# A graph layer's bias moved to ScalarE, and a degree count interleaved with another list's ranking and placement

### What does this kernel compute?

```python
# 3125 nodes x 256 channels; list A: 50000 edges sorted by dst; list B: 32768 edges among 2048 rows
def _pool_max(h, edge_src, edge_dst):
    pooled = jax.ops.segment_max(h[edge_src], edge_dst, num_segments=N)
    cnt = jax.ops.segment_sum(jnp.ones(...), edge_dst, num_segments=N)
    return jnp.where((cnt > 0)[:, None], pooled, 0)
...
h1 = relu(embeddings @ Wp1.T + bp1);  p1 = _pool_max(h1, edge_src, edge_dst)
x = relu(concat([embeddings, p1]) @ Wm1.T + bm1);  p2 = _pool_max(x, edge_src, edge_dst)
y2 = relu(concat([x, p2]) @ Wm2.T + bm2);  x = _layernorm(y2 + x, ln2_g, ln2_b)
p3 = _pool_max(x, edge_src, edge_dst)          # the third layer: x can be negative here
y3 = relu(concat([x, p3]) @ Wm3.T + bm3);  x = _layernorm(y3 + x, ln3_g, ln3_b)
# then graph attention over list B with dense experts, a mean-aggregating layer over list A, and a top-2 expert layer
```

### What was edited?

In the third layer ScalarE copies each step's PSUM products to one of two SBUF buffers, one tile at a time, with the tile's bias added (`lift`); TensorE's next use of the bank waits for that copy, and VectorE takes the maximum of four tiles with one instruction from the buffer. The separate block that counts list A's degrees is gone: its loads run in list B's stream count, 20 of its 40 half chunks in list B's ranking, behind the ranks, and the other 20 between the steps of list B's placement. Of the 45 scatters that the block carried, 6 go to the placement, 4 to the split and 35 to the third layer.

```diff
-SPREAD = {"place": 78, "count": 45, "split": 60, "rank": 33, "layer": 20}
+SPREAD = {"place": 84, "split": 64, "rank": 33, "layer": 20, "last": 35}
+COUNTED = 20
...
-            count_streams(nc, const, B)
-            rank_nodes(nc, const, B)
-            place_edges(nc, const, B, sorted_x, cleared)
-        count_degrees(nc, const, A, B)
+            counting = Degrees(nc, inner, const, A)
+            count_streams(nc, const, B, counting)
+            rank_nodes(nc, const, B, None, counting)
+            place_edges(nc, const, B, sorted_x, cleared, counting)
...
+    def build(self, dve, i):
+        L, rows, n, ramp = self.L, self.L.rows, self.L.HALF, self.const["ramp16"]
+        at = slice(i * n, (i + 1) * n)
+        if i >= 2:
+            dve.wait_ge(self.s_used, i - 1)
+        dve.tensor_tensor(self.oh_lo[0:rows, i % 2, :, :], ...lo_col..., ...ramp..., ALU.is_equal).then_inc(self.s_oh, 1)
+        dve.tensor_tensor(self.oh_hi[0:rows, i % 2, :, :], ...hi_col..., ...ramp..., ALU.is_equal).then_inc(self.s_oh, 1)
...
+    def count(self, pe, i):
+        rows = self.L.rows
+        if i == 0:
+            self.zero(True, False)
+        pe.wait_ge(self.s_oh, 2 * i + 2)
+        for j in range(self.L.HALF):
+            last = self.nc.tensor.matmul(self.counts[:, 0:NT], self.oh_lo[0:rows, i % 2, j, :], self.oh_hi[0:rows, i % 2, j, :],
+                                         start=False, stop=False, skip_group_check=True)
+        last.then_inc(self.s_used, 1)
...
 def place_edges
+        def due(j):
+            return COUNTED + (counting.halves - COUNTED) * max(0, j) // (STEPS - 2) if j < STEPS - 2 else counting.halves
...
                 last.then_inc(s_got, 1)
+                for i in range(due(j - 1), due(j)):
+                    counting.count(pe, i)
...
                 if j > 0:
                     pick(j - 1)
+                for i in range(due(j), due(j + 1)):
+                    counting.build(dve, i)
             pick(STEPS - 1)
+            counting.take(dve)
...
 def rank_nodes
                 chain.link(dve.tensor_copy(L.tile_f[:, :], L.tile_i[:, :]))
+                if counting is not None:
+                    for i in range(COUNTED):
+                        counting.build(dve, i)
+                    counting.compare(dve)
                 dve.wait_ge(L.s_rd, 16)
...
 def fused_layer
+    LIFTED = 2
...
+            def lift(c, g):
+                n = first_step(c, g)
+                t0, width = chunks[c]
+                act.wait_ge(s_mm, n + 1)
+                if n >= LIFTED:
+                    act.wait_ge(s_max, n - LIFTED + 1)
+                for j in range(width):
+                    last = act.activation(lifted[:, n % LIFTED, j, :], got[:, n % BANKS, j, :], ACT.Identity,
+                                          bias=empty[:, g, t0 + j:t0 + j + 1])
+                last.then_inc(s_lift, 1)
...
+                    if empty is not None:
+                        lift(c, g)
                     if c > 0:
                         layer(c - 1, g)
...
-                        pe.wait_ge(s_max, n - BANKS + 1)
+                        pe.wait_ge(s_max if empty is None else s_lift, n - BANKS + 1)
...
-                if empty is None:
-                    mine = acc[:, t0:t0 + width, :]
-                    dve.tensor_tensor(mine, got[:, n % BANKS, 0:width, :], mine, op).then_inc(s_max, 1)
-                else:
-                    for j in range(width):
-                        t = t0 + j
-                        last = dve.scalar_tensor_tensor(out=acc[:, t, :], in0=got[:, n % BANKS, j, :], scalar=empty[:, g, t:t + 1],
-                                                        in1=acc[:, t, :], op0=ALU.add, op1=op)
-                    last.then_inc(s_max, 1)
+                mine = acc[:, t0:t0 + width, :]
+                found = got[:, n % BANKS, 0:width, :] if empty is None else lifted[:, n % LIFTED, 0:width, :]
+                dve.tensor_tensor(mine, found, mine, op).then_inc(s_max, 1)
```

More of the change, by code:

```diff
@@ L282, in _ @@
                                                 in1=dst_col[0:rows, :], op0=ALU.mult, op1=ALU.add))
[L285 to L384, removed]
@@ L387, in count_streams, with __init__, clear, load @@
-def count_streams(nc, const, L):
+class Degrees:
+    def __init__(self, nc, ctx, const, L):
+        k = Kit(nc, ctx, L.name + "h")
+        self.nc, self.const, self.L = nc, const, L
+        self.halves = 2 * L.NCH
+        self.oh_lo = k.sb("oh_lo", [P, 2, L.HALF, P], BF16)
+        self.oh_hi = k.sb("oh_hi", [P, 2, L.HALF, NT], BF16)
+        self.per, self.part = L.edges // L.rows, L.edges // STEP // 100
+        self.here = k.sb("here", [P, self.per], I32)
+        self.next_ = k.sb("next_", [P, self.per], I32)
+        self.out_of_order = k.sb("out_of_order", [P, self.per])
+        self.wrong = k.sb("wrong", [P, 1])
+        self.wide = k.sb("wide", [P, self.part * STEP + SPAN], I32)
+        self.counts = k.ps("counts", [P, 512])
+        self.s_oh, self.s_used, self.s_done, self.s_list, self.s_seg, self.s_ch, self.s_big, self.s_wrong, self.s_tail = (
+            k.sem(n) for n in ("oh", "used", "done", "list", "seg", "ch", "big", "wrong", "tail"))
+    def clear(self, pool):
+        pool.memset(self.next_[:, :], 1 << 20).then_inc(self.s_big, 1)
+        pool.memset(self.wide[:, :], 0).then_inc(self.s_big, 1)
+        pool.memset(self.wrong[:, :], 0.0).then_inc(self.s_big, 1)
+    def load(self, sp):
+        L, per, part, here, next_, wide = self.L, self.per, self.part, self.here, self.next_, self.wide
+        dst, src, rows, edges, segments = L.dst, L.src, L.rows, L.edges, L.segments
+        whole, width = (rows - 1) * per, part * STEP
+        sp.dma_start(here[0:rows, :], dst.rearrange("(p n) -> p n", p=rows)).then_inc(self.s_list, 16)
+        sp.wait_ge(self.s_big, 3)
+        sp.dma_start(wide[0:100, 0:width], src.rearrange("(p n) -> p n", n=width)).then_inc(self.s_tail, 16)
+        sp.dma_start(wide[0:99, width:width + SPAN],
+                     src[width:edges].rearrange("(p n) -> p n", n=width)[:, 0:SPAN]).then_inc(self.s_tail, 16)
+        sp.dma_start(next_[0:rows - 1, :], dst[1:1 + whole].rearrange("(p n) -> p n", n=per)).then_inc(self.s_list, 16)
+        sp.dma_start(next_[rows - 1:rows, 0:per - 1], dst[1 + whole:edges].rearrange("(o n) -> o n", o=1)
+                     ).then_inc(self.s_list, 16)
+        sp.wait_ge(self.s_tail, 32)
+        begin = wide[0:100, 0:1]
+        sp.dma_start(segments.rearrange("(p r) n -> p r n", p=100),
+                     bass.AP(begin.tensor, begin.offset, [begin.ap[0], [STEP, part], [1, SPAN + STEP]])
+                     ).then_inc(self.s_seg, 16)
+        sp.wait_ge(self.s_list, 48)
+        sp.wait_ge(self.s_seg, 16)
+    def build(self, dve, i):
[3 more added lines that the diff above has]
+            dve.wait_ge(self.s_used, i - 1)
+        dve.tensor_tensor(self.oh_lo[0:rows, i % 2, :, :],
+                          L.lo_col[0:rows, at].rearrange("p (t o) -> p t o", o=1).to_broadcast([rows, n, P]),
+                          ramp[0:rows, :].rearrange("p (o n) -> p o n", o=1).to_broadcast([rows, n, P]),
+                          ALU.is_equal).then_inc(self.s_oh, 1)
+        dve.tensor_tensor(self.oh_hi[0:rows, i % 2, :, :],
+                          L.hi_col[0:rows, at].rearrange("p (t o) -> p t o", o=1).to_broadcast([rows, n, NT]),
+                          ramp[0:rows, 0:NT].rearrange("p (o n) -> p o n", o=1).to_broadcast([rows, n, NT]),
+                          ALU.is_equal).then_inc(self.s_oh, 1)
+    def compare(self, dve):
+        rows, chain = self.L.rows, Chain(dve, self.s_ch)
+        chain.link(dve.tensor_tensor(self.out_of_order[0:rows, :], self.here[0:rows, :], self.next_[0:rows, :], ALU.is_gt))
+        chain.link(dve.tensor_reduce(self.wrong[0:rows, :], self.out_of_order[0:rows, :], AX_X, ALU.add))
+        dve.sem_inc(self.s_wrong, 1)
+    def zero(self, start, stop):
+        zero16 = self.const["zero16"]
+        return self.nc.tensor.matmul(self.counts[:, 0:NT + 1], zero16[:, 0:P], zero16[:, 0:NT + 1], start=start, stop=stop,
+                                     skip_group_check=True)
+    def count(self, pe, i):
[7 more added lines that the diff above has]
+        last.then_inc(self.s_used, 1)
+    def close(self, pe):
+        pe.wait_ge(self.s_wrong, 1)
+        self.nc.tensor.matmul(self.counts[:, NT:NT + 1], self.const["ones"][:, :], self.wrong[:, :], start=False, stop=False,
+                              skip_group_check=True)
+        self.zero(False, True).then_inc(self.s_done, 1)
+    def take(self, dve):
+        dve.wait_ge(self.s_done, 1)
+        dve.tensor_copy(self.L.degree[:, :], self.counts[:, 0:NT]).then_inc(self.s_done, 1)
+        dve.tensor_copy(self.L.unsorted[:, :], self.counts[:, NT:NT + 1]).then_inc(self.s_done, 1)
+        dve.wait_ge(self.s_done, 3)
@@ L389, in count_streams @@
+def count_streams(nc, const, L, counting):
```

(23 more changed lines are left out.)

### What did one profiled run look like?

The page is one execution under the profiler, slowest core; times in us unless marked ns, Lnnn a source line. Parts: engine busy times, 40 slices in busy tenths (PEclk is TensorE's granted clock), DMA queues, the critical chain, the costliest instruction groups (busy, mean ns, idle before and its releaser), DMA issues. The chain is left out here.

```text
span 3187.4 us, 49964 instructions
## 1 busy us (share of the span) xinstructions
PE 2016.4 (63%) x15604; PEld 1742.5 (55%) x15612; DVE 1730.5 (54%) x4691; ACT 815.7 (26%) x1596; POOL 1752.0 (55%) x1862
## 2 busy tenths in 40 slices
PE   2174000449985998588785899980369995087940
PEld 1163000338874887466674788870358885076930
DVE  6368493457665877588985155554245663000135
ACT  0031000158663000011111266660341112033420
POOL 0376776547775777466551767676367750600046
PEclk9586555779997999789996799995689995599975
DMA  0123000257767555464443211011156560344222
GB/s 9 49 78 37 7 1 18 75 168 222 203 192 183 168 162 157 111 190 140 124 128 97 56 10 11 10 11 10 53 172 178 174 158 1 116 140 138 91 79 80
DMA packets 297144, 319.19 MB, mean 100 GB/s; under 512 B 90644, under 2 KB 260168, under 8 KB 296930
## 3 DMA queue, kind: packets, MB, share of 16 engines
q1 hardware_dynamic: 217106, 174.03, 18.3%
q0 software_dynamic: 71040, 134.50, 16.5%
q10 hardware_dynamic: 8784, 8.00, 0.8%
HBM read 245.78 MB, written 70.56 MB: 99 GB/s over the span
## 5 line engine op out<-in xcount | busy, mean ns | idle before, releaser
L1572 PE MATMUL mix_got<-mix_parts,mix_onehot 128*128 128x256 bf16 x5625 | 677.4, 281 | 117.9 <-issue 31.0
L1369 POOL DMA_INDIRECT mix_rows<-table,residue x549 | 546.8, 996 | 253.1 <-DVE acc L1636 132.2
L1572 PEld LDWEIGHTS mix_got<-mix_parts,mix_onehot 128*128 128x128 bf16 x5625 | 563.0, 101 | 218.6 <-issue 75.0
L2208 POOL DMA_INDIRECT att_rows<-gat_table,att_slots x304 | 286.9, 944 | 119.3 <-issue 87.1
L192 POOL DMA_INDIRECT slot_table_f<-src_f,slot_i_f x256 | 276.9, 1082 | 115.3 <-issue 77.1
L1620 DVE TENSOR_TENSOR acc<-mix_got,acc 128x1024 f32<-128x1024 f32 (+1 forms) x210 | 232.6, 1108 | 82.5 <-PE mix_got L1572 68.0
L1636 DVE TENSOR_TENSOR acc<-acc,mix_rows 128x256 f32<-128x256 f32 x549 | 229.0, 422 | 77.2 <-DMA mix_rows<-table,residue 48.0
L1369 POOL DMA_INDIRECT sage_rows<-table,residue x183 | 185.8, 1015 | 71.5 <-issue 38.8
L1564 PE MATMUL sage_got<-sage_parts,sage_onehot 128*128 128x256 bf16 x1875 | 219.0, 276 | 3.1 <-DVE sage_parts L1602 2.6
L1564 PEld LDWEIGHTS sage_got<-sage_parts,sage_onehot 128*128 128x128 bf16 x1875 | 185.6, 99 | 31.9 <-DVE sage_parts L1602 2.9
L2860 DVE TENSOR_TENSOR e_y<-e_down,e_b 128x256 f32<-128x256 f32 x59 | 25.0, 424 | 322.6 <-PE e_down L2816 322.6
(11 more groups left out here) (539 smaller groups left out, 3622.5 us busy)
## 6 DMA issues: line engine op xcount, KB each, us to landing
mix_onehot<-kept SPq DMA_DIRECT2D x350, 128.0 KB, 2.7
kept<-mix_onehot SPq DMA_DIRECT2D x175, 128.0 KB, 3.7
sage_onehot<-kept SPq DMA_DIRECT2D x175, 128.0 KB, 2.7
e_w<-in_L_ffn_w_dram SPq DMA_DIRECT2D x32, 512.0 KB, 4.5
mix_source<-chosen SPq DMA_DIRECT2D x90, 128.0 KB, 4.2
sorted_x<-zeros SPq DMA_DIRECT2D x8, 1152.0 KB
mix_rows<-table,residue POOLq DMA_INDIRECT x549, 3.3
e_rows<-sorted_x ACTq DMA_DIRECT2D x61, 128.0 KB
```

What stands on the lines that cost most here:

```text
L1369: pool.indirect_dma_start(rows[:, i % RING, :], None, table[:, :], bass.IndirectOffsetOnAxis(ap=slots[:, at:at + 1], axis=0)).then_inc(s_r ...
L1572: last = nc.tensor.matmul(got[:, b, j, :], onehot[:, u % UNITS, j * P:(j + 1) * P], parts[:, part, t, :], start=(m == 0 and part == 0), st ...
L2208: pool.indirect_dma_start(rows[:, r, :], None, gat_table[:, :], bass.IndirectOffsetOnAxis(ap=slots[:, quarter, s:s + 1], axis=0)).then_inc ...
```

### How fast was the old version?

| | |
|---|---|
| median of 3 runs | 3190.72 us (3186.76 to 3192.51) |
| profiled execution, its own time | 3189.12 us |
| its span | 3187.4 us |
| busy over the span: PE, DVE, ACT, POOL | 2016.4, 1730.5, 815.7, 1752.0 us |
| 147 to 271 us, placement of list B: PE, DVE, POOL | 86.44, 77.43, 74.78 us of 124 |
| 271 to 342 us, degree count of list A: PE, DVE, POOL | 17.94, 70.06, 58.66 us of 71 |
| 985 to 1320 us, most of the second layer: PE, DVE, ACT, POOL | 279.61, 246.38, 29.78, 236.03 us of 335 |
| 1340 to 1740 us, the third layer: PE, DVE, ACT, POOL | 292.39, 326.93, 49.01, 210.96 us of 400 |

### What did the forecast say?

VectorE was taken to bound the degree count and be the third layer's busiest engine, TensorE close behind. From 3190.7 us, 56 us for the count and 12 us for the third layer came off, giving 3122 us; range 3094 to 3152.

### Did it help?

The kernel now needs 0.51% less time.

The changed kernel takes 3173.63 us in the median of 5 runs (3170.62 to 3177.5), against 3190.06 us; the ratio is 0.9949, 95% interval 0.9934 to 0.9963. It is faster, clear of the noise, but by 16 us where 68 were forecast. The profiled execution took 3173.63 us and its span is 3171.9 us, 15.5 us less than before.

The account below looks back on a forecast made before the run.

Parts of the forecast that it names:

- The degree count block is worth about 75 us: List A's degree count, bound by VectorE: about 72 us for the block plus some 3 us for entering it, all on the path.
- Half of the builds cost nothing in the ranking: List B's ranking: the first 20 half chunks, 35 us, and the order comparison fit VectorE's 40.14 us wait at no cost.
- The placement grows by 19 us: List B's placement: 20 half chunks at 0.74 us each, 15 us together; matmuls and final copies bring that to about 19 us.
- Net 56 us from the count: Degree count moved into list B's stretches: 75 us gone less 19 us coming back, 56 us saved.
- The 35 scatters find room on GpSimd: Third layer: GpSimd takes the 35 scatters put there without added time.
- VectorE is the busiest engine of the third layer, so its 40 us less work are worth at most about 30 us of time: Third layer: VectorE busy 327 of 400 us, maxima falling 156 to 116 us; TensorE, 292 us busy, limits the gain.
- The copies take back over half of that gain, 18 of 30 us, and 12 are saved: Third layer: ScalarE's in-order lifts start late behind norm waits at some 37 places, taking over half the gain; 12 us saved.
- The third layer's sum: Third layer: at most about 30 us gained, over half taken back by late copies, 12 us saved.
- The strongest way to a slower kernel: Third layer: 37 places each hold VectorE and TensorE about 3.5 us, costing 130 us, kernel 3225 us; chance of slower 0.03.

### Why was the prediction wrong?

The main cause: moving the third layer's bias to ScalarE, forecast to save 12 us, cost 36. The layer, measured from the last maximum of the second layer to the first transpose behind the third, grew from 408.1 to 444.1 us, while the interleaved count saved some 54 us, close to the forecast. With the bias put back on VectorE and all else as changed, the kernel took 3132.73 us, 0.9811 of the time before, where the whole change takes 0.9949. With ScalarE's copies alone, in the kernel before, it took 3218.2 us, 1.0084. The forecast was 3122 us, and its range up to 3152 us did not hold the 3173.63 us.

- **The degree count block is worth about 75 us: right, a little low.** It was the builds of VectorE at 1.73 us each, in series with everything. 80.6 us are gone between the last slot of the placement and the split.
- **Half of the builds cost nothing in the ranking: wrong by 9.0 us.** They fit into VectorE's idle 40.14 us, with 13.27 us to spare at its end, but that wait was for GpSimd's scatters of the ranks, and beside the builds these came every 1.73 us instead of every 1.26 (19 of the 25 took 1.43 us instead of 0.96; 19 x 0.47 = 8.9 us). The idle time was taken to be free; the engine that ended it was slowed.
- **The placement grows by 19 us: too high.** It grew by 13.4 us, 0.67 us for each of the 20 half chunks; the 4 us put on top for matmuls and final copies did not show.
- **Net 56 us from the count: right, partly by luck.** It came to 58.2 us at the split, but from 80.6 - 9.0 - 13.4 and not 75 - 0 - 19: the loss that was not seen was made up by a block worth more and a placement that grew less than forecast. After a longer entry into the next ranking 53.7 us are left.
- **The 35 scatters find room on GpSimd: right alone, wrong beside the copies.** With the bias on VectorE the third layer's stretch is 407.8 us with the scatters and 408.1 without. With the copies it is 444.1 with them and 434.4 without, and with the copies put ahead of the norms 427.2 and 409.3.
- **VectorE is the busiest engine of the third layer, so its 40 us less work are worth at most about 30 us of time: the step that failed most.** The 40 us were right (the maxima went from 156.2 to 116.5 us), but VectorE's work did not set the layer's length. With the copies ahead of the norms and their products in PSUM, which removes both costs named next, the layer took 407.2 us against 408.1 before. Of the 30 us came about 1, which is no more than the noise.
- **The copies take back over half of that gain, 18 of 30 us, and 12 are saved: the mechanism right, its size too small.** ScalarE works in order, and a lift stuck behind its wait for a norm's statistics left VectorE without products. VectorE waited 78.6 us for lifted products in all, not all of it for that reason: with the lifts of the next step put ahead of the norms 34.9 us were left. In the layer's length the order cost 25 us: with the products in PSUM on both sides of the comparison, it fell from 432.6 to 407.2 us. (With the products in SBUF it fell by 17 us, from 444.1 to 427.2.)
- **Not seen, and so counted as nothing: the second operand's place.** The maximum had read one operand from PSUM; now both were in SBUF, and GpSimd's gathers took 1134 instead of 998 ns. With the lifted products written back to PSUM, the maximum as long as before, they took 1023 ns, and the stretch was 11.5 us shorter (20 us where the order had been mended first). Without the 35 scatters the slower gathers cost next to nothing: with the lifts ahead and the products in SBUF the layer took 409.3 us.
- **The third layer's sum**: forecast -30 + 18 = -12 us, measured -1 + 25 + 11.5 = +36 us, each measured term good to a few microseconds, since it is read from single executions.
- **The strongest way to a slower kernel, 3.5 us at each of 37 places: right in kind, too large.** The copies did cost more than they saved, but the whole change stayed 16 us faster, since the 54 us of the count covered it.

What stays open is why the freed 40 us of VectorE bought nothing: with both costs removed the stretch is no shorter than before, and VectorE waits 50.9 us in it for lifted products. The trace points to TensorE and the chain of the dense work, which no run tested. ScalarE waits 101.0 us there for TensorE's products. TensorE is busy 297.4 us and waits 45.3 us for VectorE before its transposes and 21.3 us for ScalarE before the projection; in the kernel before it was 295.4, 47.7 and 14.9 us, so TensorE gained nothing. Whether the longer way over ScalarE matters as well was not tried. TensorE's mean granted clock in the stretch was also lower in the changed kernel: 0.83 of full speed with 309.4 us busy, against 0.87 before and 0.87 with both costs removed. Whether that lengthened the layer by itself or only followed from TensorE's longer waits, the runs do not separate.

### What carries over to other kernels?

Work moved to an idle engine that takes its instructions in order stands behind everything that engine waits for: look at what it waits for between two of the new instructions, and put the new work ahead of those waits. Work taken off the busiest engine is time saved only if that engine sets the length: here VectorE was busy 332 of 408 us, lost 40 of them, and the stretch gained 1. Idle time of one engine is free only if the new work leaves alone the engine that ends it. Where two changes act in different stretches, time each by itself; here the sum hid a loss of 36 us behind a gain of 54.

### What did the runs show of the hardware that was not expected?

VectorE instructions with both inputs in SBUF held up GpSimd's indirect transfers. In the third layer the gather's mean went from 998 to 1134 ns with the maximum's second operand in SBUF and back to 1023 ns with it in PSUM, at the same length of the maximum (1224 and 1223 ns). In list B's ranking the scatters took 1.43 us beside the 16-bit builds and 0.96 us once these had ended. The delay is not a general slowing but a wait for the end of the VectorE instruction: of the 65 transfers in the changed kernel's third layer that started inside a 1.22 us maximum, at least 0.2 us before its end, 62 ended 0.80 to 0.85 us after it, however early they had started, so a transfer took up to 1.98 us instead of 0.95. A scatter of list B's ranks that ran from 117.41 to 118.84 us ended 0.84 us after the build that ended at 118.00.

The Trainium skill, "SBUF — State Buffer", section "Who interferes with whom", says that a VectorE instruction with two SBUF inputs contends with a GpSimd instruction that reads SBUF, because its second input comes through the read interface that the two share. Both stretches agree with that. The same section infers that such a `tensor_tensor` leaves descriptor generation alone. These indirect transfers, which take their indices from SBUF, were held up as a whole, by 0.47 us per scatter; whether it was their reading of the indices or their descriptors that waited, no run here shows.
